# Attention tail keys: the last 17 keys of four heads packed into one block of four 32-partition strips

**Profile.** How to read it: one execution, slowest core, us unless ns; L and a number is a source line. 1 busy time by engine, 2 the same in 40 slices (tenths; PEclk the granted TensorE clock), 3 DMA queues, 4 the chain that set the end, 5 groups by cost and what they waited for, 6 DMA issues and landing times.

```text
span 286.9 us, 4708 instructions
## 1 busy us (share of the span) xinstructions
PE 205.9 (72%) x1336; PEld 109.0 (38%) x1336; DVE 186.5 (65%) x463; ACT 120.9 (42%) x239; POOL 54.2 (19%) x59
## 2 busy tenths in 40 slices
PE   0666656736498879878976989788689789960733
PEld 0433412204154423545433445454344444350521
DVE  5527589499965798775587868646878527247451
ACT  2132210202245456636353756354448577860140
POOL 5652010189501200010230001111300011000030
PEclk9999975766869999999996999799979999997597
DMA  6765895065710081373128017130370021000000
GB/s 214 254 186 143 109 133 145 21 95 108 106 48 1 23 128 22 75 93 96 37 67 102 3 33 164 47 96 0 81 91 2 3 74 39 0 2 1 0 38 37
DMA packets 19719, 20.91 MB, mean 73 GB/s; under 512 B 2612, under 2 KB 16846, under 8 KB 19438
## 3 DMA queue, kind: packets, MB, share of 16 engines
q1 hardware_dynamic: 18942, 17.33, 31.3%
q0 software_dynamic: 752, 3.28, 3.1%
HBM read 8.83 MB, written 1.07 MB: 34 GB/s over the span
## 4 chain that ended last, share of the span: by engine, by line
PE 39%; DVE 32%; SPq 11%; issue 9%; DMA 4%; ACT 3%; POOL 1%; DVEq 0%; ACTq 0%; POOLq 0%
PE oacc L1035 8%; PE abank L1008 7%; DVE mx L721 6%; PE fbank L969 5%; PE bpair L1023 4%; SPq L311 4%; PE ebank L1091 3%; SPq L316 2%; DVE mold L669 2%; PE ebank L1064 2%; DMA tab_d<-tabi 2%; DVE mp L744 1%; DVE hf L670 1%; DVE kr L714 1%; DVE hq L669 1%
## 5 line engine op out<-in xcount | busy, mean ns | idle before, releaser
L721 DVE TENSOR_REDUCE mx<-abank 128x1 f32<-128x401 f32 x128 | 70.2, 571 | 33.1 <-PE abank L1008 31.2
L552 ACT ACTIVATE pT<-bpair 128x512 f32<-128x512 f32 x112 | 60.9, 597 | 59.7 <-PE bpair L1023 59.2
L1008 PE MATMUL abank<-kst,qst 97*128 97x401 bf16 x128 | 48.4, 386 | 18.0 <-DVE mx L721 17.0
L1035 PE MATMUL oacc<-pT,vaug 128*32 128x256 f32 x512 | 42.7, 407 | 0.4 <-ACT pT L552 0.4
L1023 PE MATMUL bpair<-qst,kst 100*128 100x256 bf16 x224 | 37.7, 290 | 1.1 <-issue 0.7
L1008 PEld LDWEIGHTS abank<-kst,qst 97*128 97x128 bf16 x128 | 13.2, 103 | 47.7 <-DVE mx L721 35.5
L1023 PEld LDWEIGHTS bpair<-qst,kst 100*128 100x128 bf16 x224 | 20.9, 102 | 16.1 <-ACT pT L552 6.7
L969 PE MATMUL fbank<-cT,wa 128*128 128x401 f32 x40 | 18.7, 596 | 7.4 <-DVE kr L714 3.1
L464 POOL DMA_DIRECT2D out_dram<-osb x4 | 2.5, 616 | 87.7 <-DVE osb L793 87.7
L978 PE MATMUL fbank<-wa,cT 128*128 128x256 f32 (+1 forms) x64 | 16.9, 404 | 2.5 <-DVE kr L714 1.3
L1035 PEld LDWEIGHTS oacc<-pT,vaug 128*32 128x32 f32 x512 | 10.7, 110 | 18.4 <-issue 10.9
(11 more groups left out here) (160 smaller groups left out, 295.6 us busy)
## 6 DMA issues: line engine op xcount, KB each, us to landing
kst<-kp SPq DMA_DIRECT2D x54, 128.0 KB, 4.3
qst<-qp SPq DMA_DIRECT2D x54, 64.0 KB, 2.6
cT<-ctxT_dram SPq DMA_DIRECT2D x6, 401.0 KB, 3.4
xs<-x_dram SPq DMA_DIRECT2D x6, 256.0 KB, 2.7
w1f<-w1T_dram POOLq DMA_DIRECT2D x1, 1024.0 KB, 5.0
w2f<-w2T_dram POOLq DMA_DIRECT2D x1, 1024.0 KB, 7.2
xres<-x_dram SPq DMA_DIRECT2D x4, 256.0 KB, 2.7
out_dram<-osb POOLq DMA_DIRECT2D x4, 256.0 KB, 3.0
```

Source lines behind the costliest of these rows:

```text
L552: nc.scalar.activation(pT[:, u % 2, half * 512:(half + 1) * 512], bank, ACT.Exp).then_inc(p_done, 1)
L721: nc.vector.tensor_reduce(mx[:, t * HEADS + h:t * HEADS + h + 1], abank[w % 2][:, 0:CH], AX.X, ALU.max).then_inc(mx_done, 1)
L1008: mm(abank[w % 2][:, 0:CH], qst[p][0:ROWS_A, h, t * P:(t + 1) * P], kst[p][0:ROWS_A, h, 0:CH], start=True, stop=True).then_inc(a_filled, 1)
L1035: last = mm(oacc[32 * s:32 * s + VW, g * TOK:(g + 1) * TOK], vaug[p][:, t, 4 * g + s], pT[:, u % 2, s * TOK:(s + 1) * TOK], start=(t == 0) ...
```

**Timings so far.**

- median of three executions: 288.31 us (288.22 to 289.06)
- span of the profiled execution: 286.9 us
- TensorE matmul: 205.9 us busy (72%)
- VectorE: 186.5 us (65%)
- ScalarE: 120.9 us (42%)
- GpSimd: 54.2 us (19%)

**Task.**

```python
x = rmsnorm(layernorm(x)); q = x @ wq.T; k = mem @ wk.T; v = mem @ wv.T      # 16 heads of 16
attn = einsum('blhd,bmhd->bhlm', q, k) * HD ** -0.5
attn = softmax(where(mask, attn, -inf)); attn = nan_to_num(attn)
out = einsum('bhlm,bmhd->blhd', attn, v) @ wo.T
x = x + tanh(g_xattn) * sigmoid(x @ wg.T) * out
x_q = fake_quant(layernorm(x), s1, -8, 7); h = relu(x_q @ W1_q.T + b1_q)
x = x + tanh(g_ffn) * (fake_quant(h, s2, 0, 15) @ W2_q.T + b2_q)
```

**Modification.** The three full blocks of a group stay turns as they were. The tails of two groups (8 heads) become one turn: the score of a head's tail is a product with 32 key columns written to one of four strips of 32 partitions, so one bank holds eight tails. That turn has one exp and two value products with all 128 partitions, with weights `vtail` that hold each head's values in its own strip. An item has 14 turns and 26 banks of exp, not 16 turns and 32 banks. The maxima and the other work are spread over 14 turns. The tail of V is computed once for each strip, and is copied in four pieces. K is padded to 416 columns, not 512.

```diff
-B_TURNS = GROUPS * KT
-MAXIMA_OF = (2, 1, 3, 3, 3, 3, 3, 0, 0, 2, 3, 3, 3, 3, 0, 0)
+PAIR = 2 * FULL + 1
+B_TURNS = 2 * PAIR
+BANKS = 2 * (4 * FULL + 1)
+MAXIMA_OF = (2, 2, 3, 3, 3, 3, 1, 2, 3, 3, 3, 2, 2, 0)
...
-KP = KT * P
+KP = FULL * P + TW                       # TW = 32, FULL = KT - 1
...
             for p in range(2):
+                make(nc.gpsimd.memset(cT[p][:, :, CH:], 0.0), pad_done)
+            for p in range(2):
                 make(nc.gpsimd.memset(vaug[p][:], 0.0))
-                make(nc.gpsimd.memset(vaug[p][:, :, :, HD:HD + 1], 1.0), fill_done)
+                make(nc.gpsimd.memset(vaug[p][:, :, :, HD:HD + 1], 1.0))
+                make(nc.gpsimd.memset(vtail[p][:], 0.0))
+                for s in range(4):
+                    ones = vtail[p][TW * s:TW * (s + 1), :, VW * s + HD:VW * s + HD + 1]
+                    make(nc.gpsimd.memset(ones, 1.0), fill_done if s == 3 else None)
...
 # probabilities (ScalarE)
-                for half in range(2):
-                    sc.wait_ge(b_filled, 2 * (i * B_TURNS + u) + half + 1)
...
+                for b in range(first_bank(u), first_bank(u + 1)):
+                    sc.wait_ge(b_filled, i * BANKS + b + 1)
+                    bank = abank[b % 2][:] if deep and b % 4 > 1 else bpair[:, b % 2]
+                    nc.scalar.activation(pT[:, b % 4], bank, ACT.Exp).then_inc(p_done, 1)
...
 # step (VectorE)
-                maxima(n, 20, 26)
+                maxima(n, 20, 30)
                 round_hidden(f, 0)
-                maxima(n, 26, 32)
+                maxima(n, 30, 32)
...
 # v_rows (TensorE)
+                        for s in range(4):
+                            last = mm(fbank[TW * s:TW * (s + 1), u * D:(u + 1) * D], rows, wa[:, WV, k],
+                                      start=(k == 0), stop=(k == KD - 1))
...
 # scores
+                if is_tail(u):
+                    for c in range(2):
+                        for s in range(4):
+                            h = 8 * e + 4 * c + s
+                            last = mm(bank[TW * s:TW * (s + 1), c * TOK:(c + 1) * TOK], kst[p][0:ROWS_B, h, FULL * P:KP],
+                                      qst[p][0:ROWS_B, h], start=True, stop=True)
...
 # values
+                if is_tail(u):
+                    for c in range(2):
+                        g = 2 * e + c
+                        last = mm(oacc[:, g * TOK:(g + 1) * TOK], vtail[p][:, g], pT[:, b % 4, c * TOK:(c + 1) * TOK],
+                                  start=False, stop=True, skip_group_check=True)
...
 # step (TensorE)
-                        if u == 9:
+                        if u == 8:
                             m_transposed(n, 0, gate_done, n + 1)
...
-                        if u == 5:
+                        if u == 4:
                             o_projected(f)
```

More of the change, by code:

```diff
@@ L42 @@
 KT = -(-CH // P)
-KP = KT * P
-TAIL = CH - (KT - 1) * P
+FULL = KT - 1
+TAIL = CH - FULL * P
+TW = 32
+KP = FULL * P + TW
 PARTS_K = (0, 0, 1, 1, 2, 0)
@@ L129, in gated_block @@
         xs = sb("xs", [P, QT, D], F32)
-        cT = [sb(f"cT{p}", [P, KD, CH], F32) for p in range(2)]
+        cT = [sb(f"cT{p}", [P, KD, KP], F32) for p in range(2)]
         st = sb("st", [P, QT, 6], F32)
@@ L141, in gated_block @@
         kst = [sb(f"kst{p}", [ROWS_B, HEADS, KP], BF16) for p in range(2)]
-        vaug = [sb(f"vaug{p}", [P, KT, HEADS, VW], F32) for p in range(2)]
+        vaug = [sb(f"vaug{p}", [P, FULL, HEADS, VW], F32) for p in range(2)]
+        vtail = [sb(f"vtail{p}", [P, GROUPS, P], F32) for p in range(2)]
         gate = [sb(f"gate{p}", [P, QT, D], F32) for p in range(2)]
@@ L151, in gated_block @@
         mr = sb("mr", [HEADS // 2, TOK], F32)
-        pT = sb("pT", [P, 2, 4 * TOK], F32)
+        pT = sb("pT", [P, 4, 2 * TOK], F32)
         oT = sb("oT", [P, GROUPS * TOK], F32)
@@ L237, in rows_of, with is_tail, first_bank @@
             return t[bass.ds(b, 1)].rearrange("o p t d -> (o p) t d")
+        def is_tail(u):
+            return u % PAIR == PAIR - 1
+        def first_bank(u):
+            return 2 * u - u // PAIR
         def half_of(m, e):
@@ L261, in _ @@
             sp.dma_start(wa[:, 0:2], w_attn[:, 0:2]).then_inc(wqk_in, 16)
-            sp.dma_start(cT[0][:], ctxT[0]).then_inc(ctx_in, 16)
+            sp.dma_start(cT[0][:, :, 0:CH], ctxT[0]).then_inc(ctx_in, 16)
             sp.dma_start(wa[:, 2:5], w_attn[:, 2:5]).then_inc(w_in, 16)
@@ L297, in load_ctx @@
                 hold()
-                sp.dma_start(cT[p][:], ctxT[bass.ds(v, 1)].rearrange("o p k n -> (o p) k n")).then_inc(ctx_in, 16)
+                sp.dma_start(cT[p][:, :, 0:CH], ctxT[bass.ds(v, 1)].rearrange("o p k n -> (o p) k n")).then_inc(ctx_in, 16)
             def moves(n, p, e):
                 v = bias_of(n)
-                after(sp, b_filled, 2 * ((n - 2) * B_TURNS + (e + 1) * B_TURNS // 2))
+                after(sp, b_filled, (n - 2) * BANKS + (e + 1) * BANKS // 2)
                 hold()
@@ L526, in v_rows @@
                 for u in range(2):
[L527 to L530, removed]
+                    rows = fbank[:, u * D:(u + 1) * D]
+                    if t + u < FULL:
+                        nc.scalar.activation(vaug[p][:, t + u, :, 0:HD], rows.rearrange("p (h d) -> p h d", d=HD), ACT.Copy
+                                             ).then_inc(v_done, 1)
+                        continue
+                    for s in range(4):
+                        own = slice(TW * s, TW * (s + 1))
+                        last = nc.scalar.activation(vtail[p][own, :, VW * s:VW * s + HD],
+                                                    rows[own].rearrange("p (g s d) -> p g s d", s=4, d=HD)[:, :, s], ACT.Copy)
+                    last.then_inc(v_done, 1)
             def gate_tanh(n, p):
@@ L548, in probabilities @@
                 after(sc, pv_done, i * B_TURNS + u - 1)
-                for half in range(2):
-                    sc.wait_ge(b_filled, 2 * (i * B_TURNS + u) + half + 1)
-                    bank = abank[half][:] if deep and u % 2 == 1 else bpair[:, half]
-                    nc.scalar.activation(pT[:, u % 2, half * 512:(half + 1) * 512], bank, ACT.Exp
-                                         ).then_inc(p_done, 1)
+                for b in range(first_bank(u), first_bank(u + 1)):
+                    sc.wait_ge(b_filled, i * BANKS + b + 1)
+                    bank = abank[b % 2][:] if deep and b % 4 > 1 else bpair[:, b % 2]
+                    nc.scalar.activation(pT[:, b % 4], bank, ACT.Exp).then_inc(p_done, 1)
             def o_copy(i):
@@ L968, in k_heads @@
                 for k in range(KD):
-                    last = mm(fbank[:, 0:CH], wa[:, WK, k, o * P:(o + 1) * P], cT[p][:, k], start=(k == 0), stop=(k == KD - 1))
+                    last = mm(fbank[:, 0:CH], wa[:, WK, k, o * P:(o + 1) * P], cT[p][:, k, 0:CH], start=(k == 0), stop=(k == KD - 1))
                 last.then_inc(filled[f"k{o}"], 1)
@@ L975, in v_rows @@
                 for u in range(2):
-                    kn = TAIL if t + u == KT - 1 else P
                     for k in range(KD):
-                        last = mm(fbank[0:kn, u * D:(u + 1) * D], cT[p][:, k, (t + u) * P:(t + u) * P + kn], wa[:, WV, k],
-                                  start=(k == 0), stop=(k == KD - 1))
+                        rows = cT[p][:, k, (t + u) * P:(t + u) * P + (P if t + u < FULL else TW)]
+                        if t + u < FULL:
+                            last = mm(fbank[:, u * D:(u + 1) * D], rows, wa[:, WV, k], start=(k == 0), stop=(k == KD - 1))
+                            continue
+                        for s in range(4):
+                            last = mm(fbank[TW * s:TW * (s + 1), u * D:(u + 1) * D], rows, wa[:, WV, k],
+                                      start=(k == 0), stop=(k == KD - 1))
                 last.then_inc(filled["v01" if t == 0 else "v23"], 1)
@@ L1012, in scores @@
             def scores(i, p, u, half, deep):
[L1014 to L1017, removed]
+                e, r = u // PAIR, u % PAIR
+                b = first_bank(u) + half
+                if r == 0:
+                    pe.wait_ge(mrow_in[e], 48 * (i + 1))
+                if deep and b in (2, 3):
                     pe.wait_ge(mx_done, (i + 1) * A_TURNS)
-                else:
[L1020 to L1025, removed]
+                elif deep and b > 3:
+                    pe.wait_ge(p_done, i * BANKS + b - 3)
+                else:
+                    after(pe, p_done, i * BANKS + b - 1)
+                bank = abank[b % 2][:] if deep and b % 4 > 1 else bpair[:, b % 2]
+                if is_tail(u):
+                    for c in range(2):
+                        for s in range(4):
+                            h = 8 * e + 4 * c + s
+                            last = mm(bank[TW * s:TW * (s + 1), c * TOK:(c + 1) * TOK], kst[p][0:ROWS_B, h, FULL * P:KP],
+                                      qst[p][0:ROWS_B, h], start=True, stop=True)
+                else:
```

(26 more changed lines are left out.)

**Outcome.** New time over old: 1.0469, so slower.

| | before | after |
|---|---|---|
| median | 288.56 us (288.22 to 289.06) | 302.10 us (301.47 to 304.05) |
| ratio | | 1.0469 (95% interval 1.0414 to 1.0524) |
| span of the profiled execution | 286.9 us | 302.2 us |
| TensorE busy / mean granted clock | 205.9 us / 0.896 | 208.2 us / 0.840 |
| ScalarE busy | 120.9 us | 110.8 us |

A time in us is the median of all executions, and some executions of a kernel run in a slower state at a lower clock, so each ratio compares the undisturbed ones alone. The change is 13.5 us slower. ScalarE does 10 us less; TensorE runs 48 fewer matmul records and is busier, at a lower clock.

The account below looks back on a forecast made before the run. It took TensorE and ScalarE as both full in the last step, and VectorE's maxima as pacing the stretch behind the norm; 1.8 + 4 + 1 = 6.8, less about 1, gave 5.8 us saved: 282.5 us, range 279.0 to 286.7.

Parts of the forecast that it names:

- The sum of the packed work: Two tail turns, 2.22 us, become one packed turn: about 0.9 us saved a pair, 1.8 an item, kept whole in the last step.
- The extra work: Four copies of V's tail and the longer fills: about 1 us taken off the expected gain.
- two turns vanish: Steps of items 1 and 2: fewer maxima in the last hidden turns and two turns gone, within 2 us gained each.
- the slower way: Items 1 and 2: hidden layer starts 2.9 us later, feed-forward exposes its whole rounding; ends at about 290 us; slower: 0.09.
- The rows behind the norm: From the norm to the feed-forward, 152.8 to 168.6 us: paced by VectorE's maxima at about 0.56 us each.
- The norm's wait: Items 1 and 2: maximum 20, ahead of xq's transposition, waits for VectorE behind the norm; hidden layer starts 2.9 us later.

**Why the prediction was wrong.**

I predicted 282.5 us, 5.8 us faster; the kernel took 302.1 us, 13.5 us slower than the 288.6 us before. The main cause is the order of the other work in TensorE's queue, not the packed tails. With nothing packed, but the maxima spread as in the packed kernel and the feed-forward's second product right behind the last hidden one, the kernel took 308.1 us (ratio 1.0598). With the tails packed and these placings mended, it took 289.1 us (ratio 0.9945, on a chip where the kernel before took 289.9). I had booked 2 us of gain for each of the steps of items 1 and 2 and 1 us for item 0; in the traces they became 2.6, 8.7 and 3.3 us longer. Two steps of the working failed, and a row behind the second was misread.

**The sum of the packed work was about right.** I took 0.45 us for eight narrow scores if strips overlap, and 0.86 us for the two full-width value products. The trace shows 0.40 us and, from the first product's start to the next work, 0.96 us. I took 1.8 us for the last step, where no work ahead is queued; it fell from 23.59 to 22.51 us, 1.1 us. The part of that step where the item before is finished has waits of its own (1.45 us for the transposed attention), which took the rest. The narrow products run in strips side by side: the Trainium skill, "TensorEngine Tiling (Array Packing)", section "Key Properties", says that tiles can load weights and multiply in parallel, and the trace agrees, with 0.40 us for eight against 0.60 us for four with all 128 columns.

**The extra work was small.** I took 1 us for V's tail copies and the longer fills. The first scores of item 0 came at 69.56 us, 2.1 us later than before, but with one maximum moved and all the same fills they came at 67.87 us, 0.4 us later. Most of the rest was K's projection at half clock, 2.87 us where it took 1.51. That isn't a price of packing: with nothing packed, the maxima spread as in the packed kernel and the feed-forward's product behind the last hidden one, it took 2.88 us and the scores came at 69.70.

**The step that failed: turn 1 wasn't read at all.** The prediction has no term for the first seven turns, and looked only at the norm in turns 7 to 9 and behind. The change put a second maximum in turn 1. Its score product needs a bank that VectorE reads only behind the norm of the next x, so TensorE stood there (5.13 us in item 0, 2.60 and 2.64 us in items 1 and 2) with V's second half and the values of turn 0 behind it, which before had run during that norm. In items 1 and 2 the next wait for a maximum grew as well, from 1.61 to 2.35 us. With that one maximum moved to turn 6, and nothing else, the kernel took 296.8 us, ratio 1.0278: 5.5 us back. A queue that is served in order makes every instruction behind the blocked one wait too. The Trainium skill, "TensorE: Matmul & The Clock Gate", section "Part 2: What happens when you issue a matmul", states that matmuls stay in program order and only weight loads are pulled ahead; the trace agrees, as V's products start at 81.12 us, 0.31 us behind the maximum's product that started at 80.81.

**The step that failed second: "two turns vanish" was booked as a gain.** I wrote that the last hidden turns carry fewer maxima and that two turns vanish, worth 2 us in each of two steps. The two turns behind the last hidden product had filled the time in which ScalarE and VectorE round the hidden layer. Without them TensorE stood 2.57 us for it, for 0.92 before, and then ran the product in 3.45 us in item 1 and 2.66 in item 2, for 1.92. The time from the last hidden product to the first scores of the next step was 7.4 us before in both steps, and 8.4 us after, though less work lies in it. With the product issued behind the last values the packed kernel with one maximum out of turn 1 and none in turns 7 and 8 went from a ratio of 1.0141 to 0.9945, 5.7 us; with it moved the other way, from the last turn to turn 13 of the unpacked kernel that has the packed one's spread, from 1.0241 to 1.0598, 10 us. I had named this exposure in the sentence on the slower way, but priced that way at about 290 us and gave it 9 chances in 100. The chain's length, 3.2 to 3.4 us from the hidden product to the feed-forward, could be read before: in item 1 ScalarE finished the last hidden layer 1.8 us after the product's start, and VectorE's two passes take 0.69 us each.

**The rows behind the norm were misread.** I took the stretch from xq to the feed-forward, 152.8 to 168.6 us, as paced by VectorE's maxima, from one row of five that ran back to back in 2.80 us. In the first half of that stretch VectorE waited for TensorE, 1.75 and 0.77 us before single maxima, while the trace shows no wait of TensorE until 163.48 us. So that row didn't bear the 2 us that I took for fewer maxima there. From the timeline of VectorE before:

```profile
154.93 0.57 DVE L721 TENSOR_REDUCE mx<-abank 128x1 f32<-128x401 f32 x1 [1.75 <-PE abank L1008]
...
158.77 0.58 DVE L721 TENSOR_REDUCE mx<-abank 128x1 f32<-128x401 f32 x1 [0.77 <-PE abank L1008]
```

**The norm's wait, that I had feared, is not shown as a cause.** I named maximum 20 ahead of the transposition of xq (the rounded input of the feed-forward) as the strongest way to slower. It did stand there, and xq came 3 us later behind the norm. But with turns 7 and 8 emptied of maxima alone, the kernel took 302.0 us, ratio 1.0446, against 1.0469: VectorE's maxima have to run somewhere, and they moved ahead of the hidden products, the last of which came 11.1 and 13.2 us behind xq for 8.4 and 9.0. Together with the move in turn 1 it may be worth about 4 us (1.0278 to 1.0141, with intervals that overlap). That is left open.

**The clock was left out of the sum.** A wait can be paid a second time. TensorE's granted clock is 1.0 (2.4 GHz) in the stretch of the last step; in the step of item 2 its mean was 0.94 before and 0.81 after, over stretches at 1.2 GHz and at 2.4. In that step TensorE was 4.6 us longer busy with fewer records, beside 4.1 us more of idle time, so over half of the 8.7 us lost there is the clock's. In the step of item 1 the granted clock went only from 0.94 to 0.91: with the same 4.1 us more of idle time TensorE was 1.5 us shorter busy, and 2.6 us were lost. The Trainium skill, "TensorE: Matmul & The Clock Gate", section "Part 1: The HAM clock gate (the "warmup" mystery)", gives these two levels, 1.2 GHz after idleness and 2.4 GHz when busy; the trace agrees with 1.93 us and 1.07 us for the same tail of V, behind the wait of 5.13 us and, with that maximum moved, ahead of it. The granted clock fell where TensorE had stood, but not at every such place, as the two steps have nearly the same waits. So the waits are shown as the cause, by the two kinds of moves above, and how much the clock adds to each stays open.

**What to carry to other kernels.**

On an engine that serves its queue in order, ask of each wait what lies behind it and what lies between a product and its consumer: work put into a gap is worth its time, and work taken out of a gap is worth nothing, or less if the gap then holds back others. When a loop loses turns, list everything that was hung on the turn numbers and find for each the latency that the lost turns covered. A new wait on TensorE can cost more than its length: the same 4.1 us of new idle time cost 2.6 us in one step, where the clock hardly fell, and 8.7 us in the next, where it did.

**What the runs showed of the hardware that was not expected.**

- Eight products of 100 rows by 32 columns, two to each strip, took 0.40 us of records where four of 128 columns took 0.60 us, both 256 wide at full clock.
- One product in the wrong place cost 1.9% of the kernel, and one call moved by two turns cost 3.6% (1.0241 to 1.0598).
- In the same kernel the two steps lost unequally, 2.6 and 8.7 us, with the same waits within 0.1 us at six places. In item 1 V's tail ran in 1.07 us behind the wait for the maximum, in item 2 in 1.94 us behind a wait of the same length (2.60 and 2.64 us): whether the clock had fallen was not set by the length of that wait alone.

The tail of V of items 1 and 2 in the timeline of the kernel after:

```profile
127.80 0.34 PE L1036 MATMUL abank<-kst,qst 97*128 97x401 bf16 x1 [2.60 <-DVE mx L745]
127.98 1.03 PE L1003 MATMUL fbank<-wa,cT 128*128 128x256 f32 x4
128.94 1.07 PE L1006 MATMUL fbank<-wa,cT 128*32 128x256 f32 x16
...
185.36 0.52 PE L1036 MATMUL abank<-kst,qst 97*128 97x401 bf16 x1 [2.64 <-DVE mx L745]
185.67 1.91 PE L1003 MATMUL fbank<-wa,cT 128*128 128x256 f32 x4
187.51 1.94 PE L1006 MATMUL fbank<-wa,cT 128*32 128x256 f32 x16
```
